# Row-by-row top-nine steps for the second image of a two-stage MoE and channel-attention kernel

## The chip, the core and the metric

The kernel runs on one core of a Trainium2 chip. The metric is device time in microseconds of one execution; lower is better. TensorE (PE) multiplies, VectorE (DVE) and GpSimd (POOL) do elementwise and reducing work, ScalarE (ACT) copies, scales and evaluates functions, and SyncE issues most DMAs. The engines run side by side and hand work to each other through semaphores.

## The reference, cut to what matters

The input is two images of 256 channels by 256 positions. A first residual stage is a group norm and a mixture of eight experts; the change does not touch it. The second stage is this, per image, on the group-normed `xt`:

```python
q, k, v = split(xt @ w_qkv.T)                       # each 256 channels x 256 positions
scores = einsum('bdn,ben->bde', q, k) * SCALE       # 256 x 256: channel against channel
mask = top 9 of each row of scores, plus the diagonal
attn = softmax(where(mask, scores, -inf))
out = einsum('bde,ben->bdn', attn, v)
x = x + out @ w_proj.T + b_proj
```

## The kernel before, in words

Every engine has its own instruction list, written out by hand in a block of its own, and semaphores with waits order the lists against each other. An engine takes its list strictly in order, so a wait holds everything behind it on that engine.

Products are formed in three passes to reach full accuracy: each operand is split into a high part and a low remainder, and PE adds high by high, high by low and low by high. So most tensors exist as `..._hi` and `..._lo`, and each low part is made on DVE, POOL or ACT from the whole value and its high part.

In the attention stage a 256-row matrix is two blocks of 128 rows. `b` is the image, `t` (or `dt`, `et`) the block, and `r = 2*b + t`. For each image the steps are:

- PE: `qk` (q and k), `v_mm` (v, block by block), `score_mm` (scores), `weigh` (the projection weights by the attention, into `pt_bank`), `project` (that result by v). ACT copies the high parts out; `leave_rest` and `qk_rest` on PE subtract a high part in the bank, so that ACT can copy the low part out.
- DVE: `mark_eight` finds the eight largest scores of each row and overwrites them with a marker, `mark_ninth` finds the ninth by a maximum over what is left (line 1192) and marks it (line 1196). POOL's `mark_diagonal` marks the diagonal (line 398). DVE's `keep_top` multiplies the marked places with the exponentials from ACT, sums each row (line 1205) and takes the reciprocal (line 1210). Then `attn_high` scales block 0 on ACT (line 433, a helper for all copies) and block 1 on DVE (line 1216), and `attn_low` makes the remainders (line 1221 on DVE; for block 0 of image 0 `attn_whole` on line 405 and a subtraction on line 291, both on POOL).
- POOL: `v_low` (line 291) makes the low half of v for one block of one image; `negate_max` prepares the bias of the exponential.

Image 0 and image 1 are interleaved: PE works on one while the other passes through DVE, POOL and ACT. In the order of PE's list the end of the kernel is `score_mm(1)`, `v_mm(0, 1)`, `weigh(0)`, `v_mm(1, 1)`, `project(0)`, `weigh(1)`, `project(1)`; after that DVE adds bias and residual (`finish`, line 1234) and two queues store the result.

POOL's list from `mark_diagonal(0)` on is, before the change: `attn_whole(0, 0)`, `attn_low(0, 0)`, `negate_max(1)`, `v_low(0, 1)`, `v_low(1, 0)`, `mark_diagonal(1)`, `v_low(1, 1)`.

Of the kernel before, what the change touches and what calls it, by code (L numbers as in the profile page):

```python
# [46 lines left out]
LQK, LV, LP = 0, CT * 2 * C, CT * 3 * C  # L47
# [7 lines left out]
def build_program(nc, x, w_moe, w_gate, w_attn, bias, out, gate_rows):  # L55
# [3 lines left out]
    with ExitStack() as ctx:  # L59
# [74 lines left out]
        wl_hi = sb("wl_hi", [P, WL], F32R)  # L134
        wl_lo = sb("wl_lo", [P, WL], F32R)
# [8 lines left out]
        score8, score9, kept = (spent_gates[:, k, :, :] for k in range(3))  # L144
        best8 = sb("best8", [P, B * CT, 8])
        ninth = sb("ninth", [P, B * CT, 8])
        neg_max = sb("neg_max", [P, B * CT])
        expo = sb("expo", [P, B * CT, C])
        row_sum = sb("row_sum", [P, B * CT])
        row_inv = sb("row_inv", [P, B * CT])  # L150
# [132 lines left out]
        def _(pool):  # L283
# [103 lines left out]
            def v_low(b, et):  # L387
                pool.wait_ge(v_ready[b], et + 1)
                pool.wait_ge(v_hi_ready[b], et + 1)
                cols = slice(et * N, (et + 1) * N)  # L390
                low(v_lo[:, b, cols], v[:, b, cols], v_hi[:, b, cols], v_lo_ready[b])
# [10 lines left out]
            def attn_whole(b, t):  # L402
                r = CT * b + t
                pool.wait_ge(inv_ready, b + 1)
                nc.gpsimd.tensor_scalar(attn[:], kept[:, r, :], row_inv[:, r:r + 1], None, ALU.mult).then_inc(attn_ready, 1)

            def attn_low(b, t):
                r = CT * b + t
                pool.wait_ge(attn_ready, 1)
                pool.wait_ge(attn_hi_ready[t], b + 1)  # L410
                low(attn_lo[:, r, :], attn[:], attn_hi[:, r, :], attn_lo_ready[t])
# [9 lines left out]
            v_low(0, 0)  # L421
            mark_diagonal(0)
            attn_whole(0, 0)
            attn_low(0, 0)
            negate_max(1)
            v_low(0, 1)
            v_low(1, 0)
            mark_diagonal(1)
            v_low(1, 1)

# [1 line left out]
        def _(act):  # L432
# [155 lines left out]
                nc.scalar.activation(expo[:, r, :], s_bank[b][t][:, 0:C], ACT.Exp, bias=neg_max[:, r:r + 1],  # L588
                                     scale=SCALE).then_inc(expo_ready, 1)

            def attn_high(b):

                r = CT * b
                act.wait_ge(inv_ready, b + 1)
                copy(attn_hi[:, r, :], kept[:, r, :], scale=row_inv[:, r:r + 1]).then_inc(attn_hi_ready[0], 1)

            def pt_high(b, et):
                act.wait_ge(pt_ps, CT * b + et + 1)
# [17 lines left out]
            for n in range(NT):  # L616
                qk_low(1, n)
            v_high(1, 0)
            attn_high(0)
            v_high(0, 1)  # L620
            for et in range(CT):
                pt_high(0, et)
                exponent(1, et)
            for et in range(CT):
                pt_low(0, et)
            attn_high(1)
            v_high(1, 1)
            for et in range(CT):
                pt_high(1, et)
# [6 lines left out]
        def _(pe):  # L636
# [198 lines left out]
            def qk(b):  # L835

                for n in range(NT):
                    for k, (xx, w) in enumerate(((xn_hi, wl_hi), (xn_hi, wl_lo), (xn_lo, wl_hi))):
                        if n == NT - 1 and k == 2:
                            qk_rest(b, 0)  # L840
                        for t in range(CT):
                            if n == 0 and k == 0:
                                pe.wait_ge(xn_hi_ready[t], B + b + 1)
                            if n == 0 and k == 2:
                                pe.wait_ge(*((xn_lo_ready, B * CT + b + 1), (xn_lo_by_pool, b + 1))[t])
                            c = LQK + t * 2 * C
                            last = mm(qk_bank[b][n][:], xx[:, t, b, n * P:(n + 1) * P], w[:, c:c + 2 * C],  # L847
                                      start=(k == 0 and t == 0), stop=(k == 2 and t == CT - 1))
                    last.then_inc(qk_ps, 1)

            def v_mm(b, et):

# [26 lines left out]
                        if n == NT - 1:  # L879
                            last.then_inc(score_ps, 1)  # L880

            def weigh(b):

                def attn_pass(et, k, w, a):
                    for dt in (1, 0):
                        if et == 0 and k != 1:
                            pe.wait_ge((attn_lo_ready if k else attn_hi_ready)[dt], b + 1)
                        c = LP + dt * C
                        last = mm(pt_bank[b][et][:, 0:C], a[:, CT * b + dt, et * P:(et + 1) * P], w[:, c:c + C],  # L889
                                  start=(k == 0 and dt == 1), stop=(k == 2 and dt == 0))  # L890
                    return last

                attn_pass(0, 0, wl_hi, attn_hi)
                attn_pass(0, 1, wl_lo, attn_hi)
                attn_pass(1, 0, wl_hi, attn_hi)
                attn_pass(0, 2, wl_hi, attn_lo).then_inc(pt_ps, 1)
                attn_pass(1, 1, wl_lo, attn_hi)
                attn_pass(1, 2, wl_hi, attn_lo).then_inc(pt_ps, 1)

            def project(b):  # L900

# [27 lines left out]
            v_mm(1, 0)  # L929
            score_mm(1)  # L930
            v_mm(0, 1)
            weigh(0)
            v_mm(1, 1)
            project(0)
            weigh(1)
            project(1)

        @block.vector
        def _(dve):
# [243 lines left out]
                    nc.vector.match_replace(score8[:, r + t, :], best8[:, r + t, :], s_bank[b][t][:, 0:C],  # L1183
                                            NEG).then_inc(eight_marked[t], 1)

            def mark_ninth(b):

                r = CT * b
                for t in range(CT):
                    dve.wait_ge(eight_marked[t], b + 1)  # L1190
                dve.wait_ge(zeroed, 2)
                nc.vector.tensor_reduce(ninth[:, r:r + CT, 0], score8[:, r:r + CT, :], mybir.AxisListType.X,
                                        ALU.max).then_inc(ninth_ready, 1)
                dve.wait_ge(ninth_ready, b + 1)
                for t in range(CT):
                    nc.vector.match_replace(score9[:, r + t, :], ninth[:, r + t, :], score8[:, r + t, :],
                                            NEG).then_inc(ninth_marked, 1)

            def keep_top(b):

                for t in range(CT):
                    r = CT * b + t
                    dve.wait_ge(diag_marked, r + 1)
                    dve.wait_ge(expo_ready, r + 1)
                    nc.vector.scalar_tensor_tensor(out=kept[:, r, :], in0=score9[:, r, :], scalar=NEG,
                                                   in1=expo[:, r, :], op0=ALU.is_equal, op1=ALU.mult,
                                                   accum_out=row_sum[:, r:r + 1]).then_inc(kept_ready, 1)
                rows = slice(CT * b, CT * (b + 1))
                dve.wait_ge(kept_ready, CT * (b + 1))
                nc.vector.reciprocal(row_inv[:, rows], row_sum[:, rows]).then_inc(inv_ready, 1)  # L1210

            def attn_high(b):

                r = CT * b + 1
                dve.wait_ge(inv_ready, b + 1)
                ts_op(attn_hi[:, r, :], kept[:, r, :], row_inv[:, r:r + 1], None, ALU.mult).then_inc(attn_hi_ready[1], 1)

            def attn_low(b, t):
                r = CT * b + t
# [37 lines left out]
            qk_low(1)  # L1257
            norm_parts(2, 1)
            mark_eight(0)
            mark_ninth(0)  # L1260
            keep_top(0)
            attn_high(0)
            attn_low(0, 1)
            mark_eight(1)
            mark_ninth(1)
            keep_top(1)
            attn_high(1)
            for t in (1, 0):
                attn_low(1, t)
            dve.wait_ge(bias_in, 16)  # L1270
            finish(0)
# [36 lines left out]
```

## Time and profile before

| | |
|---|---|
| median of 3 runs | 103.25 us (103.21 to 103.44) |
| the profiled execution | 103.69 us |
| its span, first to last instruction | 102.0 us |
| PE busy | 95.9 us, 94% of the span |
| DVE busy | 74.3 us, 73% |
| ACT busy | 54.0 us, 53% |
| POOL busy | 48.5 us, 48% |
| chain that ended last, by engine | PE 84%, DVE 6%, DMA 3%, POOL 2% |
| granted TensorE clock | 1.0 of full speed |

The times in the rows are microseconds from the span's start. A line number is that of the kernel before. The profile names the chain that ended last by following each instruction back to what released it; a share of it is time on which the end depended. What lies around the span, 1.7 us here, belongs to the execution's time but holds no instruction of the program.

### The profile page before, as it was taken

How to read it: one execution, taken by the hardware profiler on the slowest of the kernel's cores; microseconds unless marked ns; L12 is line 12 of the kernel's file. 1: busy time of each engine (PE TensorE's matmuls, PEld its weight loads, DVE VectorE, ACT ScalarE, POOL GpSimd, SP SyncE). 2: the span in 40 equal slices, each digit the busy share in tenths (PEclk: the TensorE clock that was granted, in tenths of full speed). 3: DMA queues.
4: the chain of work that ended last, by engine and by line, in shares of the span. 5: the costliest groups of instructions: out<-in, count | busy, mean ns of one | idle time of the engine just before them, and what ended most of it. 6: DMA issues, size and time to landing. Idle time of an engine off the chain costs nothing.

```text
span 102.0 us, 1731 instructions
## 1 busy us (share of the span) xinstructions
PE 95.9 (94%) x537; PEld 80.7 (79%) x537; DVE 74.3 (73%) x192; ACT 54.0 (53%) x119; POOL 48.5 (48%) x77
## 2 busy tenths in 40 slices
PE   5985999999999999999999999999999999999890
PEld 3765878778888888788888889899999788899770
DVE  1599458699769688758758455579487999998971
ACT  5139681546561755583483471834332955878430
POOL 6405695990236532733743734684222225468110
DMA  2799940064898003601950000000000000000033
GB/s 59 236 272 374 421 184 0 3 157 165 214 357 355 0 0 46 269 0 45 364 215 0 0 0 0 0 0 6 0 0 3 0 0 0 6 0 0 0 103 103
DMA packets 3336, 10.09 MB, mean 99 GB/s; under 512 B 632, under 2 KB 1656, under 8 KB 3200
## 3 DMA queue, kind: packets, MB, share of 16 engines
q1 hardware_dynamic: 3040, 9.73, 28.0%
q10 hardware_dynamic: 288, 0.26, 0.8%
q8 instruction: 4, 0.07, 0.3%
q14 instruction: 4, 0.03, 0.1%
HBM read 9.45 MB, written 0.54 MB: 98 GB/s over the span
## 4 chain that ended last, share of the span: by engine, by line
PE 84%; DVE 6%; DMA 3%; POOL 2%; issue 1%; ACT 1%; DVEq 0%; SPq 0%; POOLq 0%
PE bank L671 42%; PE bank L758 22%; PE bank L847 6%; PE bank L865 3%; PE bank L697 3%; DMA x_sb<-x 3%; PE bank L858 2%; PE bank L889 2%; PE bank L911 1%; POOL v_lo L291 1%; DVE stats_by_col L957 1%; PE bank L828 1%; PE bank L726 1%; DVE centred L1008 0%; DVE expo L1234 0%
## 5 line engine op out<-in xcount | busy, mean ns | idle before, releaser
L291 POOL TENSOR_TENSOR w_lo<-w_raw,w_hi 128x256 fp32r<-128x256 f32 (+1 forms) x31 | 31.8, 1049 | 27.6 <-ACT w_hi L433 24.4
L433 ACT ACTIVATE h_hi<-h 128x512 fp32r<-128x512 f32 (+1 forms) x18 | 10.5, 585 | 25.8 <-DVE h L1065 25.8
L671 PE MATMUL bank<-xn_lo,w_hi 128*128 128x512 f32 (+1 forms) x68 | 19.7, 371 | 0.0
L671 PE MATMUL bank<-xn_hi,w_lo 128*128 128x512 f32 (+1 forms) x68 | 19.6, 369 | 0.0
L671 PE MATMUL bank<-xn_hi,w_hi 128*128 128x512 f32 (+1 forms) x68 | 19.6, 369 | 0.0
L1056 DVE TENSOR_TENSOR ungated<-gelu,bank 128x512 f32<-128x512 f32 (+1 forms) x18 | 11.3, 627 | 9.4 <-ACT gelu L477 4.8
L1065 DVE TENSOR_TENSOR h<-ungated,gates 128x512 f32<-128x512 f32 (+1 forms) x18 | 15.5, 866 | 0.4
L954 DVE TENSOR_TENSOR h_lo<-h,h_hi 128x512 fp32r<-128x512 f32 (+1 forms) x16 | 10.5, 658 | 6.3 <-ACT h_hi L433 6.2
L433 ACT ACTIVATE w_hi<-w_raw 128x512 fp32r<-128x512 f32 (+1 forms) x32 | 14.9, 509 | 0.1
L671 PEld LDWEIGHTS bank<-xn_hi,w_lo 128*128 128x128 f32 x68 | 12.2, 188 | 2.5 <-POOL w_lo L291 0.2
L671 PEld LDWEIGHTS bank<-xn_hi,w_hi 128*128 128x128 f32 x68 | 12.2, 188 | 2.3
L671 PEld LDWEIGHTS bank<-xn_lo,w_hi 128*128 128x128 f32 x68 | 12.1, 188 | 2.2
L477 ACT ACTIVATE gelu<-bank 128x512 f32<-128x512 f32 (+1 forms) x18 | 9.7, 537 | 4.7 <-PE bank L671 4.3
L758 PE MATMUL bank<-h_hi,w_hi 128*128 128x256 f32 (+1 forms) x44 | 11.2, 336 | 0.0
L758 PE MATMUL bank<-h_lo,w_hi 128*128 128x256 f32 (+1 forms) x44 | 11.1, 333 | 0.0
L758 PE MATMUL bank<-h_hi,w_lo 128*128 128x256 f32 (+1 forms) x44 | 11.0, 331 | 0.0
L758 PEld LDWEIGHTS bank<-h_hi,w_hi 128*128 128x128 f32 x44 | 7.6, 189 | 1.1
L758 PEld LDWEIGHTS bank<-h_hi,w_lo 128*128 128x128 f32 x44 | 7.5, 189 | 0.9
L758 PEld LDWEIGHTS bank<-h_lo,w_hi 128*128 128x128 f32 x44 | 7.5, 189 | 0.8
L642 PE MATMUL bank<-still 128*128 128x256 bf16 x34 | 5.9, 357 | 1.2 <-DVE still L1024 1.2
L288 POOL TENSOR_TENSOR rstd<-variance,minus_half 128x2 f32<-128x2 f32 x4 | 2.9, 720 | 8.7 <-DVE variance L1003 6.1
L642 PEld LDWEIGHTS bank<-still 128*128 128x128 bf16 x34 | 4.3, 128 | 2.6 <-DVE still L1024 1.2
(156 smaller groups left out, 145.6 us busy)
## 6 DMA issues: line engine op xcount, KB each, us to landing
w_raw<-w_moe SPq DMA_DIRECT2D x7, 768.0 KB, 6.5
gates<-gate_rows SPq DMA_DIRECT2D x3, 512.0 KB, 5.0
wl_raw<-w_attn SPq DMA_DIRECT2D x1, 1024.0 KB, 10.0
x_sb<-x SPq DMA_DIRECT2D x4, 128.0 KB, 2.8
w_raw<-w_moe SPq DMA_DIRECT2D x1, 512.0 KB, 4.5
w_raw<-w_moe SPq DMA_DIRECT2D x1, 256.0 KB, 3.5
out<-expo SPq DMA_DIRECT2D x2, 128.0 KB, 1.7
out<-expo ACTq DMA_DIRECT2D x2, 128.0 KB, 1.7
```

Source lines behind the costliest of these rows:

```text
L291: nc.gpsimd.tensor_tensor(out_, whole, hi.bitcast(F32), ALU.subtract).then_inc(s, 1)
L433: copy = lambda out_, in_, **k: nc.scalar.activation(out_, in_, ACT.Copy, **k)
L477: nc.scalar.activation(gelu[:, f, cols], a_ps[f][:, cols], ACT.Gelu).then_inc(gelu_ready, 1)
L642: mm(into[:, 0:N], still[:, 0:P], still[:, 0:N], start=True, stop=True)
L671: last = mm(ps[:, cols], w, xx, start=(k == 0 and t == 0), stop=(k == 2 and t == CT - 1))
L697: return mm((a_ps, b_ps)[m][0][:, image(b)], w[:, 0, col:col + P], xx[:, t, b, :], start=(k == 0 and b == 0 and t == 0), stop=(k == 2 and ...
L758: done = mm(into(t), w[:, s, c:c + P], hh[:, s, f, cols], start=(t in first and k == 0), stop=(last and k == 2), skip_group_check=True)
L847: last = mm(qk_bank[b][n][:], xx[:, t, b, n * P:(n + 1) * P], w[:, c:c + 2 * C], start=(k == 0 and t == 0), stop=(k == 2 and t == CT - 1))
L865: return mm(s_bank[b][dt][:, 0:C], q[:, b, n, dt * P:(dt + 1) * P], kk[:, b, n, C:2 * C], **flags)
L954: tt_op(out_, whole, hi.bitcast(F32), ALU.subtract).then_inc(s, 1)
L1056: tt_op(ungated[:, s, f, cols], gelu[:, f, cols], b_ps[f][:, cols], ALU.mult).then_inc(ungated_ready, 1)
L1065: tt_op(h[:, f, cols], ungated[:, s, f, cols], gates[:, bass.ds(e * T + cols.start, cols.stop - cols.start)], ALU.mult).then_inc(h_ready, 1)
```

## The change

Five edits, four of them for image 1 alone.

1. `mark_ninth(1)` and `keep_top(1)` are done block by block: the maximum over 128 x 512 becomes two over 128 x 256, each followed by the marking of its block; the kept exponentials, the row sum and the reciprocal of block 0 come ahead of those of block 1. `inv_ready` counts 2 after block 0 of image 1 and 3 after block 1.
2. `attn_high` of image 1 is done on ACT for both blocks, each when its own reciprocal is there; DVE's line 1216 remains for image 0. DVE's `attn_low` of image 1 goes by blocks 0, 1 instead of 1, 0.
3. `weigh(1)` becomes `last_weigh`: first the four products with the high half of block 0, then, for each output block, the two products with the high half of block 1 and the two with the low halves. `weigh(0)` is `first_weigh` with the order it had.
4. `v_low(1, 0)` moves on POOL from the place ahead of `mark_diagonal(1)` to the place between `attn_whole(0, 0)` and `attn_low(0, 0)`.
5. In `qk(1)` the product `qk_rest(1, 0)` moves from ahead of the last two products of q and k to behind them.

```diff
@@ POOL @@
             attn_whole(0, 0)
+            v_low(1, 0)
             attn_low(0, 0)
             negate_max(1)
             v_low(0, 1)
-            v_low(1, 0)
             mark_diagonal(1)
             v_low(1, 1)
@@ ACT @@
+            def attn_high(b, t):
+                r = CT * b + t
+                act.wait_ge(inv_ready, r if b else 1)
+                copy(attn_hi[:, r, :], kept[:, r, :], scale=row_inv[:, r:r + 1]).then_inc(attn_hi_ready[t], 1)
...
-            attn_high(0)
+            attn_high(0, 0)
...
                 pt_low(0, et)
-            attn_high(1)
+            for t in range(CT):
+                attn_high(1, t)
             v_high(1, 1)
@@ PE @@
-                        if n == NT - 1 and k == 2:
+                        if n == NT - 1 and k == 2 and b == 0:
                             qk_rest(b, 0)
...
                     last.then_inc(qk_ps, 1)
+                if b:
+                    qk_rest(b, 0)
...
+            def attn_mm(b, et, k, dt, **flags):
+                w, a = ((wl_hi, attn_hi), (wl_lo, attn_hi), (wl_hi, attn_lo))[k]
+                c = LP + dt * C
+                return mm(pt_bank[b][et][:, 0:C], a[:, CT * b + dt, et * P:(et + 1) * P], w[:, c:c + C], **flags)
...
+            def last_weigh():
+
+                def attn_pass(et, k, dt):
+                    if k != 1:
+                        pe.wait_ge((attn_lo_ready if k else attn_hi_ready)[dt], 2)
+                    return attn_mm(1, et, k, dt, start=(k == 0 and dt == 0), stop=(k == 2 and dt == CT - 1))
+
+                for et in range(CT):
+                    for k in range(2):
+                        attn_pass(et, k, 0)
+                for et in range(CT):
+                    for k, dt in ((0, 1), (1, 1), (2, 0), (2, 1)):
+                        last = attn_pass(et, k, dt)
+                    last.then_inc(pt_ps, 1)
@@ DVE @@
-            def mark_ninth(b):
+            def mark_ninth(b, rows):
                 r = CT * b
-                for t in range(CT):
+                for t in rows:
                     dve.wait_ge(eight_marked[t], b + 1)
                 dve.wait_ge(zeroed, 2)
-                nc.vector.tensor_reduce(ninth[:, r:r + CT, 0], score8[:, r:r + CT, :], mybir.AxisListType.X,
-                                        ALU.max).then_inc(ninth_ready, 1)
-                dve.wait_ge(ninth_ready, b + 1)
-                for t in range(CT):
+                nc.vector.tensor_reduce(ninth[:, r + rows[0]:r + rows[-1] + 1, 0], score8[:, r + rows[0]:r + rows[-1] + 1, :],
+                                        mybir.AxisListType.X, ALU.max).then_inc(ninth_ready, 1)
+                dve.wait_ge(ninth_ready, b + rows[0] + 1)
+                for t in rows:
                     nc.vector.match_replace(score9[:, r + t, :], ninth[:, r + t, :], score8[:, r + t, :],
...
-            def keep_top(b):
+            def keep_top(b, rows):
-                for t in range(CT):
+                for t in rows:
...
-                rows = slice(CT * b, CT * (b + 1))
-                dve.wait_ge(kept_ready, CT * (b + 1))
-                nc.vector.reciprocal(row_inv[:, rows], row_sum[:, rows]).then_inc(inv_ready, 1)
+                cols = slice(CT * b + rows[0], r + 1)
+                dve.wait_ge(kept_ready, r + 1)
+                nc.vector.reciprocal(row_inv[:, cols], row_sum[:, cols]).then_inc(inv_ready, 1)
...
             mark_eight(1)
-            mark_ninth(1)
-            keep_top(1)
-            attn_high(1)
-            for t in (1, 0):
+            for t in range(CT):
+                mark_ninth(1, (t,))
+            for t in range(CT):
+                keep_top(1, (t,))
+            for t in range(CT):
                 attn_low(1, t)
```

## Rows read from the trace of the kernel before

**Rows 1.** Chain that ended last, 92 to 98 us: start, us, engine, what.

```profile
92.36 1.17 POOL v_lo L291 x2
...
95.37 0.36 DVE attn_hi L1216
...
95.78 1.78 PE bank L889 x12
```

**Rows 2.** Timeline of PE: start, us, instruction, count [idle before and releaser].

```profile
92.06 0.40 PE L889 MATMUL bank<-wl_hi,attn_lo 128*128 128x256 f32 x2
...
95.16 0.28 PE L911 MATMUL bank<-v_hi,pt_lo 128*128 128x256 f32 x1
95.78 0.54 PE L889 MATMUL bank<-wl_hi,attn_hi 128*128 128x256 f32 x2 [0.34 <-DVE attn_hi L1216]
...
96.63 0.45 PE L889 MATMUL bank<-wl_hi,attn_lo 128*128 128x256 f32 x2
```

**Rows 3.** Timeline of POOL, same columns.

```profile
87.92 0.79 POOL L398 TENSOR_SCALAR_AFFINE_SELECT gates<-gates 128x256 f32<-128x256 f32 x2 [1.01 <-DVE gates L1196]
89.64 1.09 POOL L405 TENSOR_SCALAR attn<-gates,row_inv 128x256 f32<-128x256 f32 x1 [0.93 <-DVE row_inv L1210]
91.11 0.75 POOL L291 TENSOR_TENSOR attn_lo<-attn,attn_hi 128x256 fp32r<-128x256 f32 x1 [0.38 <-ACT attn_hi L433]
91.94 0.22 POOL L418 TENSOR_SCALAR neg_max<-best 128x2 f32<-128x2 f32 x1
92.36 1.44 POOL L291 TENSOR_TENSOR v_lo<-v,v_hi 128x256 fp32r<-128x256 f32 x2 [0.21 <-ACT v_hi L433]
93.75 0.76 POOL L398 TENSOR_SCALAR_AFFINE_SELECT gates<-gates 128x256 f32<-128x256 f32 x2
```

**Rows 4.** Timeline of DVE, same columns.

```profile
87.36 0.41 DVE L1196 MATCH_REPLACE8 gates<-ninth,gates 128x256 f32<-128x256 f32 x1
...
91.75 0.41 DVE L1183 MATCH_REPLACE8 gates<-best,bank 128x256 f32<-128x256 f32 x1
92.25 0.69 DVE L1192 TENSOR_REDUCE ninth<-gates 128x2 f32<-128x512 f32 x1
...
93.06 0.41 DVE L1196 MATCH_REPLACE8 gates<-ninth,gates 128x256 f32<-128x256 f32 x1
...
93.45 0.41 DVE L1196 MATCH_REPLACE8 gates<-ninth,gates 128x256 f32<-128x256 f32 x1
94.19 0.60 DVE L1205 SCALAR_TENSOR_TENSOR gates<-gates,expo 128x256 f32<-128x256 f32 x1 [0.33 <-POOL gates L398]
...
94.71 0.42 DVE L1205 SCALAR_TENSOR_TENSOR gates<-gates,expo 128x256 f32<-128x256 f32 x1
...
95.17 0.17 DVE L1210 RECIPROCAL row_inv<-row_sum 128x2 f32<-128x2 f32 x1
...
95.76 0.88 DVE L1221 SCALAR_TENSOR_TENSOR attn_lo<-gates,row_inv,attn_hi 128x256 fp32r<-128x256 f32 x2
```

**Rows 5.** Timeline of ACT, same columns.

```profile
89.42 0.60 ACT L433 ACTIVATE qk_lo<-bank 128x512 fp32r<-128x512 f32 x1 [0.17 <-PE bank L828]
...
90.18 0.39 ACT L433 ACTIVATE v_hi<-bank 128x256 fp32r<-128x256 f32 x1
...
93.40 0.49 ACT L588 ACTIVATE expo<-bank,neg_max 128x256 f32<-128x256 f32 x1
93.80 0.66 ACT L433 ACTIVATE pt_lo<-bank 128x256 fp32r<-128x256 f32 x2
95.37 0.51 ACT L433 ACTIVATE attn_hi<-gates,row_inv 128x256 fp32r<-128x256 f32 x1 [0.92 <-DVE row_inv L1210]
```

**Rows 6.** Line 984, a shorter reduction: ns min/median/max, first and last start.

```profile
L984 DVE TENSOR_REDUCE sums<-turned x2: 286/287/288, 5.7 to 81.4; 128x8 f32<-128x128 f32 x2
```

**Rows 7.** DVE and POOL in an expert: columns of rows 2.

```profile
37.61 0.69 DVE L954 TENSOR_TENSOR h_lo<-h,h_hi 128x512 fp32r<-128x512 f32 x1 [0.36 <-ACT h_hi L433]
...
37.96 0.95 POOL L291 TENSOR_TENSOR w_lo<-w_raw,w_hi 128x256 fp32r<-128x256 f32 x1 [1.60 <-ACT w_hi L433]
```

More of the change, by code:

```diff
@@ L589, in exponent @@
                                      scale=SCALE).then_inc(expo_ready, 1)
[L591 to L595, printed above, removed]
+            def attn_high(b, t):
+                r = CT * b + t
+                act.wait_ge(inv_ready, r if b else 1)
+                copy(attn_hi[:, r, :], kept[:, r, :], scale=row_inv[:, r:r + 1]).then_inc(attn_hi_ready[t], 1)
             def pt_high(b, et):
@@ L880, in score_mm, with first_weigh, attn_pass @@
                             last.then_inc(score_ps, 1)
-            def weigh(b):
-                def attn_pass(et, k, w, a):
+            def attn_mm(b, et, k, dt, **flags):
+                w, a = ((wl_hi, attn_hi), (wl_lo, attn_hi), (wl_hi, attn_lo))[k]
+                c = LP + dt * C
+                return mm(pt_bank[b][et][:, 0:C], a[:, CT * b + dt, et * P:(et + 1) * P], w[:, c:c + C], **flags)
+            def first_weigh():
+                def attn_pass(et, k):
                     for dt in (1, 0):
                         if et == 0 and k != 1:
[L887 to L890, printed above, removed]
-                    return last
[L893 to L898, printed above, removed]
+                            pe.wait_ge((attn_lo_ready if k else attn_hi_ready)[dt], 1)
+                        last = attn_mm(0, et, k, dt, start=(k == 0 and dt == 1), stop=(k == 2 and dt == 0))
+                    return last
+                attn_pass(0, 0)
+                attn_pass(0, 1)
+                attn_pass(1, 0)
+                attn_pass(0, 2).then_inc(pt_ps, 1)
+                attn_pass(1, 1)
+                attn_pass(1, 2).then_inc(pt_ps, 1)
+            def last_weigh():
[10 more added lines that the diff above has]
+                    last.then_inc(pt_ps, 1)
             def project(b):
@@ L931, in _ @@
             v_mm(0, 1)
-            weigh(0)
+            first_weigh()
             v_mm(1, 1)
             project(0)
-            weigh(1)
+            last_weigh()
             project(1)
@@ L1207, in keep_top, with attn_high @@
                                                    accum_out=row_sum[:, r:r + 1]).then_inc(kept_ready, 1)
-                rows = slice(CT * b, CT * (b + 1))
-                dve.wait_ge(kept_ready, CT * (b + 1))
-                nc.vector.reciprocal(row_inv[:, rows], row_sum[:, rows]).then_inc(inv_ready, 1)
[L1212 to L1216, printed above, removed]
+                cols = slice(CT * b + rows[0], r + 1)
+                dve.wait_ge(kept_ready, r + 1)
+                nc.vector.reciprocal(row_inv[:, cols], row_sum[:, cols]).then_inc(inv_ready, 1)
+            def attn_high():
+                dve.wait_ge(inv_ready, 1)
+                ts_op(attn_hi[:, 1, :], kept[:, 1, :], row_inv[:, 1:2], None, ALU.mult).then_inc(attn_hi_ready[1], 1)
             def attn_low(b, t):
@@ L1259, in _ @@
             mark_eight(0)
-            mark_ninth(0)
-            keep_top(0)
-            attn_high(0)
+            mark_ninth(0, (0, 1))
+            keep_top(0, (0, 1))
+            attn_high()
             attn_low(0, 1)
             mark_eight(1)
-            mark_ninth(1)
-            keep_top(1)
-            attn_high(1)
-            for t in (1, 0):
+            for t in range(CT):
[3 more added lines that the diff above has]
+            for t in range(CT):
                 attn_low(1, t)
```

## The prediction

> **What bounds the kernel now.** I read the page first: PE is busy for nearly the whole span, so the end moves only if PE's list gets shorter or PE waits less. The change takes no product off PE, so the question is where PE waits in the attention stage. The chain that ended last answers it [rows 1]. Up to 91.5 us it is all PE. Then it leaves PE for POOL (two low halves of v, then the marking of the diagonal), passes through DVE and returns to PE only at 95.78, where the weighing of image 1 starts. PE's timeline [rows 2] shows the same gap from the other side: PE finishes the projection of image 0 with a product that starts at 95.16, could issue its next at 95.28, and stands idle for 0.34 us by the profile. Of the 12 products of that weighing the first pair takes 0.54 us and the pair with the low halves 0.45 where an undisturbed pair takes 0.40. So the low halves, ready at 95.76 + 0.88 = 96.64 on DVE [rows 4], hold PE once more. That time, 96.64, is what I follow: all that comes after it (a last product, the copy of `pt_hi`, the projection, the final addition, the store) is unchanged work in unchanged order, so the end moves by as much as the last low half of the attention of image 1.
>
> Within the chain POOL is late for a plain reason. The marks of block 0 are ready on DVE at 93.06 + 0.41 = 93.47, yet POOL starts the diagonal only at 93.75, because the two low halves of v, 1.44 us together from 92.36, are in front [rows 3, 4]. DVE then waits, begins the kept products at 94.19, and has both reciprocals at 95.17 + 0.17 = 95.34 [rows 4].
>
> **The row steps on DVE (edit 1).** The last mark of the eight ends at 91.75 + 0.41 = 92.16, and the reduction waits until 92.25 for it [rows 4]. The new first reduction needs only the marks of block 0, so it follows without a wait; successive instructions on DVE overlap by a little (the two markings of the ninth start 0.39 apart though each takes 0.41 and loads its values first), so I put it at 92.10. Its price is not in the trace. A reduction over 512 elements takes 0.69 us [rows 4], one over 128 takes 0.287 [rows 6]; the line through both gives 0.42 for 256. The bounds are 0.29 and 0.69, and I take 0.42, between two rows of the same kind of instruction. A marking starts 0.12 us after its reduction ends (92.25 + 0.69 = 92.94, then 93.06). So: block 0 reduced 92.10 to 92.52, marked 92.64 to 93.05; block 1 reduced from 92.97 to 93.39, marked 93.51 to 93.92. Block 0 is ready 0.42 us sooner than before, block 1 0.06 later (93.86 before).
>
> **POOL (edit 4).** `attn_whole` ends at 89.64 + 1.09 = 90.73, and the copy that `v_low(1, 0)` needs ends at 90.18 + 0.39 = 90.57 [rows 3, 5], so the moved low half costs its own 0.72 us there with no wait: 90.73 to 91.45. `attn_low(0, 0)` follows with 0.75 and ends at 92.20, where it ended at 91.86. Queued behind it are the negated maximum (0.08 + 0.22, to 92.50) and `v_low(0, 1)` (0.72, to 93.22). The exponentials that need the negated maximum move little: that of block 1 started at 93.40 and ended at 93.89 [rows 5], and block 0's comes in front of it. With the delay of PE below added, that is 94.04 and about 93.55. Then the diagonal of block 0, wanted from 93.05 on, runs 93.22 to 93.62 (about 0.40 each: two take 0.79 and 0.76). The diagonal of block 1 starts 0.15 after its marks, as in image 0, where the marks ended at 87.36 + 0.41 = 87.77 and POOL started at 87.92: 94.07, and alone it would end at 94.47.
>
> **What waits for the later `attn_low(0, 0)`.** PE, in `first_weigh`. Before, the product with this low half was the second of the pair at 92.06, so at 92.18 [rows 2]. Now it can start at 92.20 + 0.05 = 92.25, and a pair that had to wait costs up to 0.14 more than another (0.54 against 0.40). I put PE's delay at 0.15 us, between 0.07 and 0.21. It passes to `v_mm(1, 1)`, `project(0)` and ACT's copies between them, so PE is free for the weighing of image 1 at 95.43 instead of 95.28. What hides this is PE's own wait at 95.78; without that cover it would cost its 0.15 in full.
>
> **The kept products (edit 1 again), and a collision.** DVE is free for block 0 at about 93.84, and diagonal and exponential are there. The instruction takes 0.42 us [rows 4], so 94.26. But the diagonal of block 1 wants to start on POOL at 94.07, in the middle of it. Two rows bound what this costs. A kept product that started at 94.19, just after the second diagonal, took 0.60, and finished 0.28 after that diagonal (93.75 + 0.76 = 94.51). And POOL's 256-wide subtraction at 37.96, started while DVE's two-input instruction of 37.61 to 38.30 was running, took 0.95 instead of 0.72 to 0.75, so 0.2 more for 0.34 of overlap [rows 3, 7]. So whoever starts second loses. Here DVE starts first by 0.23 us and the overlap is 0.19: the diagonal loses between 0 and 0.19, and I take 0.15, which puts its end at 94.62. Block 0's reciprocal needs 0.04 + 0.17, so 94.47. Block 1: kept product 94.66 to 95.08 (0.04 after the diagonal, as at 94.19), reciprocal 95.12 to 95.29.
>
> The Trainium skill (page "SBUF — State Buffer", section "Who interferes with whom") says of this that DVE and GpSimd share a pair of ports under an exclusive lock, so that the loser is fully blocked and does not merely slow down. The row at 94.19 agrees: its last 0.28 us lie behind the diagonal's end. By that rule the diagonal would start at 94.26 and end at 94.66, and the sum would be 0.26 us instead of 0.30.
>
> **Both high halves on ACT (edit 2).** ACT's earlier work ends at 93.80 + 0.66 = 94.46 [rows 5], some 94.61 with PE's delay, so block 0's high half starts at about 94.5 and ends at 95.0. It is off the path, since PE is free only at 95.43. Block 1's starts 0.03 after its reciprocal, 95.32, and takes 0.51 [rows 5] where DVE took 0.36 [rows 1]: 95.83. This edit alone costs 0.15 on the path; it frees DVE, which makes the low half of block 0 meanwhile. Block 1's low half then runs from 95.86 for 0.48 us (the pair took 0.88, the second one 0.40 after the first) and is done at 96.34.
>
> **Products in order of arrival (edit 3).** From 95.43 four products at 0.12 us use block 0's high half, to 95.90; block 1's high half can be used from 95.83 + 0.05 = 95.88. Three more, to 96.26; the next needs the last low half, at 96.34 + 0.05 = 96.39. PE thus has 0.13 us to spare, and behind this product four remain, as many as before.
>
> **`qk_rest` (edit 5).** PE's work is the same. ACT gets the second half of q and k about 0.3 us sooner, but behind it ACT waits for PE's other rest product anyway (0.17 us at 89.42 [rows 5]); I count nothing. If that cover were gone it would be at most those 0.17 us.
>
> **The sum.** 96.64 - 96.34 = 0.30 us. The profiled execution took 103.69 us, a span of 102.0 and 1.7 around it; it would take 103.39. The median of the runs is 103.25, 0.44 below it, and the forecast for the median is 103.25 - 0.30 = 102.95. About 0.2% (0.2 us) is what a measurement of this kernel can tell from no change.
>
> **The rivals.**
>
> *No collision.* The diagonal loses nothing and ends at 94.47; block 1's kept product starts at 94.51, 0.15 earlier. That gives 0.45, or 102.80. The row at 37.96 speaks against it. Chance 0.10.
>
> *The collision goes the other way, no measurable change.* Should DVE come to block 0's kept product after the diagonal of block 1 has started, the product ends 0.28 after that diagonal, at 94.75, as the row at 94.19 did. Then the reciprocal until 94.96, block 1's kept product until about 95.32, 0.24 later than summed. That leaves 0.06: 103.19. It needs block 0 to be late by 0.23 us, through its exponential or diagonal, and the sum has both 0.2 us early. The page named above describes the same. Chance 0.14.
>
> *PE becomes the bound.* If PE's delay in `first_weigh` is 0.4 to 0.55 instead of 0.15, the weighing runs into it, the 0.13 to spare is used up and 0.03 to 0.18 of the gain is left, about 103.15. Chance 0.08.
>
> *Slower, by the moved low half of v.* The same place, further on. Each 0.1 us by which `attn_low(0, 0)` ends later than 92.20 delays PE by 0.1. From 92.63 on, so for a PE delay over 0.58, the end is later than before. For it: that POOL work has taken up to 0.95 and 1.09 us instead of some 0.75 beside DVE [rows 3, 7]; two such losses of 0.2 and 0.35 would make PE 0.70 late, a result of about 103.37. Against it: between 90.7 and 92.2 DVE takes its maxima and marks from the score banks, and the subtraction at 91.11 beside them took a plain 0.75. Chance 0.06.
>
> *The split does not shorten the reduction.* Were each of the two reductions as dear as the whole, 0.69, block 1 would be 0.54 later and the end 0.24 later, 103.49; the gain is gone at 0.57 each. The line of rows 4 and 6 speaks against it. Chance 0.05.
>
> **How the numbers follow.** The forecast itself, 102.95, has 0.57, with a range of its own of 102.85 to 103.04. Faster by over 0.2%: forecast and no collision, 0.67. Within 0.2%: the turned collision and the bound on PE, 0.22. Slower: 0.11. The range for 8 in 10 takes in no collision below, with 0.1 for what the trace can't show, and the turned collision above: 102.70 to 103.25. It leaves out the two slower cases.
>
> **What would show it.** In the profile after: line 1192's successors near 0.42 us; the marks of block 0 ending near 93.05; the diagonal of block 1 longer than 0.40; the kept product of block 0 at 0.42 and starting near 93.84; ACT's two high halves of image 1 starting near 94.5 and 95.32; the last low half done near 96.34; PE waiting for it and not for the first high half; `attn_low(0, 0)` ending near 92.20 and PE's pair behind it late by 0.15. The prediction is wrong if the last low half isn't about 0.3 us earlier, or if the end doesn't follow it.

## The result, and the profile after

| | before | after |
|---|---|---|
| median of 15 runs | 103.44 us | 102.99 us |
| ratio, 95% interval | | 0.9953 (0.9939 to 0.9967) |
| the profiled execution | 103.69 us | 103.38 us |
| its span | 102.0 us | 101.6 us |
| from the start of image 1's q and k to the last additions | 14.07 us | 13.50 us |

The kernel became faster by 0.45 us, by the interval 0.34 to 0.63. The last line of the table is read from the two traces; differences of such stretches are formed before rounding, so 0.56 here. The stages ahead, which the change leaves alone, took 0.24 us longer in the profiled execution after (q and k of image 1 start at 85.10 instead of 84.86), as they vary from one execution to the next, so times after are compared from that start on. A repetition of the changed kernel gave the same 13.50.

The chain that ended last, after, answers to [rows 1] (start, us, engine, what):

```profile
90.90 0.71 PE bank L860 x6
91.61 0.82 PE bank L887 x7
92.43 0.01 issue
92.44 0.85 PE bank L887 x5
...
95.82 1.42 PE bank L887 x12
```

POOL, DVE and the wait ahead of image 1's weighing are gone from this part of it. The one wait that it shows here is inside the weighing of image 0, at 92.43. (PE's weight loads also wait some 0.2 us for ACT at 90.15, for the low half of q and k, and at 97.24, for the copy of `pt_hi`; both are about as long in the kernel before.) PE's timeline, after, against [rows 2]:

```profile
92.15 0.67 PE L887 MATMUL bank<-wl_hi,attn_lo 128*128 128x256 f32 x2
...
95.54 0.28 PE L931 MATMUL bank<-v_hi,pt_lo 128*128 128x256 f32 x1
95.66 0.28 PE L887 MATMUL bank<-wl_hi,attn_hi 128*128 128x256 f32 x1
...
96.37 0.40 PE L887 MATMUL bank<-wl_hi,attn_lo 128*128 128x256 f32 x2
```

The pair at 92.15 takes 0.67 instead of 0.40: that is PE's wait for the later low half, some 0.28 us. The weighing of image 1 follows the last product of image 0 without a gap, and its pair with low halves takes a plain 0.40: PE waits for none of them. How close it came shows in the weight loads (PEld), which take in the attention and run ahead of their products:

```profile
96.25 0.31 PEld L887 LDWEIGHTS bank<-wl_hi,attn_lo 128*128 128x128 f32 x2
```

The second load of this pair starts at 96.37 (96.25 + 0.31 - 0.19), and the last low half is ready at 96.31, as shown below. POOL after, against [rows 3]:

```profile
91.64 0.74 POOL L291 TENSOR_TENSOR attn_lo<-attn,attn_hi 128x256 fp32r<-128x256 f32 x1
...
93.46 0.40 POOL L398 TENSOR_SCALAR_AFFINE_SELECT gates<-gates 128x256 f32<-128x256 f32 x1
94.10 0.48 POOL L398 TENSOR_SCALAR_AFFINE_SELECT gates<-gates 128x256 f32<-128x256 f32 x1 [0.24 <-DVE gates L1216]
96.49 0.74 POOL L291 TENSOR_TENSOR v_lo<-v,v_hi 128x256 fp32r<-128x256 f32 x1 [1.91 <-ACT v_hi L433]
```

DVE after, against [rows 4]:

```profile
91.85 0.41 DVE L1203 MATCH_REPLACE8 gates<-best,bank 128x256 f32<-128x256 f32 x1
92.18 0.40 DVE L1212 TENSOR_REDUCE ninth<-gates 128x1 f32<-128x256 f32 x1
...
93.54 0.41 DVE L1216 MATCH_REPLACE8 gates<-ninth,gates 128x256 f32<-128x256 f32 x1
93.89 0.42 DVE L1225 SCALAR_TENSOR_TENSOR gates<-gates,expo 128x256 f32<-128x256 f32 x1
...
94.61 0.43 DVE L1225 SCALAR_TENSOR_TENSOR gates<-gates,expo 128x256 f32<-128x256 f32 x1
...
95.25 1.06 DVE L1240 SCALAR_TENSOR_TENSOR attn_lo<-gates,row_inv,attn_hi 128x256 fp32r<-128x256 f32 x2
```

The two reductions take 0.40 and 0.41, the kept product of block 0 is at its plain 0.42, and the diagonal at 94.10, which starts before that product has ended, takes 0.48 instead of 0.40. The last low half is done at 96.31, which is 11.21 us after the start of q and k; before it was 11.78 (96.64 - 84.86). So it came 0.57 sooner, where 0.30 was forecast. Of these 0.57, 0.14 were there already when the eight maxima were marked (92.26 after, 7.16 from the start, against 7.30). That part comes from nothing the prediction had counted. PE's weight loads show it. Before (PE's products and ACT's copy first, then the loads):

```profile
87.19 0.47 PE L828 MATMUL bank<-qk_hi,neg_ident 128*128 128x512 f32 x1
87.50 0.63 PE L847 MATMUL bank<-wl_hi,xn_lo 128*128 128x512 f32 x2
...
86.45 0.60 ACT L433 ACTIVATE qk_hi<-bank 128x512 fp32r<-128x512 f32 x1 [1.06 <-PE bank L847]
...
87.16 0.19 PEld L828 LDWEIGHTS bank<-qk_hi,neg_ident 128*128 128x128 f32 x1 [0.25 <-issue]
87.27 0.42 PEld L847 LDWEIGHTS bank<-wl_hi,xn_lo 128*128 128x128 f32 x2
...
88.88 0.19 PEld L828 LDWEIGHTS bank<-qk_hi,neg_ident 128*128 128x128 f32 x1
```

and after:

```profile
87.67 0.19 PEld L828 LDWEIGHTS bank<-qk_hi,neg_ident 128*128 128x128 f32 x1
87.90 0.42 PEld L860 LDWEIGHTS bank<-xn_hi,wl_hi 128*128 128x128 f32 x2
...
88.96 0.19 PEld L828 LDWEIGHTS bank<-qk_hi,neg_ident 128*128 128x128 f32 x1
```

Before, the load for the rest product started after 0.25 us of idle time and only 0.03 us ahead of its product; after, it starts 0.23 ahead (87.67, product at 87.90). The profile names no releaser, but in PE's list the load stands behind the wait for ACT's copy, which ended at 87.05, 0.11 ahead of the load. The product itself is recorded as starting in time, at 87.19, but the next one started only 0.31 us later, where a product of this size takes 0.23; the second rest product lost the same. After, the steps take 0.23 and 0.24.

### The profile page after: what moved, and what is told of

Its sections match the earlier page's. It is cut to its first block, busy times and chain, and to the rows that moved or that the text cites. A ratio compares the mean times of both kernels' runs of the same rounds, so it can differ in the third digit from the quotient of the medians.

```text
span 101.6 us, 1734 instructions
## 1 busy us (share of the span) xinstructions
PE 96.5 (95%) x537; PEld 81.1 (80%) x537; DVE 74.2 (73%) x193; ACT 54.4 (54%) x120; POOL 48.7 (48%) x77
## 4 chain that ended last, share of the span: by engine, by line
PE 88%; DVE 4%; DMA 3%; SPq 1%; issue 1%; DVEq 0%
PE bank L671 42%; PE bank L758 22%; PE bank L847 6%; PE bank L867 3%; PE bank L887 3%; PE bank L697 3%; DMA x_sb<-x 3%; PE bank L860 3%; PE bank L931 3%; SPq L248 1%; PE bank L828 1%; PE bank L726 1%; DVE centred L1028 0%; DVE expo L1253 0%; PE bank L744 0%
## 5 line engine op out<-in xcount | busy, mean ns | idle before, releaser
L642 PE MATMUL bank<-still 128*128 128x256 bf16 x34 | 6.7, 392 | 1.2 <-DVE still L1044 1.2
```

The lines of the kernel that those rows point to most:

```text
L642: mm(into[:, 0:N], still[:, 0:P], still[:, 0:N], start=True, stop=True)
```

## The experiments

Each of the five edits is undone by itself in the changed kernel, two are made by themselves in the kernel before, and four kernels follow questions that came up. "Stretch" is the time from the start of image 1's q and k to the last additions, from one trace each.

| run | kernel | ratio to before (95%) | stretch, us |
|---|---|---|---|
| | before | 1 | 14.07 |
| | after | 0.9953 (0.9939 to 0.9967) | 13.50 |
| e1_rest_back | after, edit 5 undone | 0.9962 (0.9947 to 0.9977) | 13.60 |
| e2_rest_only | before, edit 5 alone | 0.9981 (0.9961 to 1.0) | 13.94 |
| e3_vlow_back | after, edit 4 undone | 0.9991 (0.997 to 1.0013) | 13.89 |
| e4_vlow_only | before, edit 4 alone | 0.9992 (0.9975 to 1.0009) | 13.97 |
| e5_rows_joined | after, edit 1 undone | 0.9987 (0.9967 to 1.0008) | 13.98 |
| e6_weigh1_old | after, edit 3 undone | 0.9972 (0.9953 to 0.9991) | 13.80 |
| e7_hi_on_dve | after, edit 2 undone for block 1 | 1.0006 (0.9993 to 1.0019) | 14.10 |
| e8_vlow_after | after, `v_low(1, 0)` one place back | 0.9979 (0.9961 to 0.9996) | 13.77 |
| e9_weigh0_order | after, weighing of image 0 reordered | 0.9943 (0.9922 to 0.9964) | 13.47 |
| e10_hi_dve_gate | e7 with `v_low(1, 1)` held back | 0.9953 (0.9937 to 0.997) | 13.60 |
| e11_split0_rest | a further version | 0.9932 (0.9908 to 0.9955) | 13.36 |
| e12_after_again | after | 0.9953 (0.9932 to 0.9974) | 13.50 |

### Edit 5: undone, and alone

```diff
-                        if n == NT - 1 and k == 2 and b == 0:
+                        if n == NT - 1 and k == 2:
                             qk_rest(b, 0)
...
-                if b:
-                    qk_rest(b, 0)
```

> The changed kernel with edit 5 undone: the product qk_rest(1, 0) stands ahead of the last two products of q and k again. Theory: in the kernel before, PE's weight load for each of the two rest products of image 1 waited for ACT's copy (loads at 87.16 and 88.88 instead of directly behind the one in front), which stretched the step to the next product from 0.23 to 0.31 us each time; edit 5 took both waits away, 0.16 us on PE in front of the scores. Then undoing it puts the two steps of 0.31 back, the first maximum of image 1 starts 0.1 to 0.15 later, PE's wait in the weighing of image 0 shrinks from 0.28 to about 0.12, and the time is 0.05 to 0.15 us above the changed kernel: 0.30 to 0.40 below the kernel before (ratio 0.996 to 0.997). Rival, as predicted: edit 5 is worth nothing, and the ratio stays at 0.9953, with steps of 0.23.

The run e2_rest_only makes edit 5 alone, the reverse of this diff, in the kernel before.

> The kernel before with edit 5 alone. Theory: both steps behind the rest products take 0.23 instead of 0.31, the scores of image 1 are done 0.16 us earlier, DVE's first maximum of image 1 starts about 0.15 earlier, the two low halves of v on POOL, which wait for ACT's copy of v, move 0.13 earlier too, and the end is 0.10 to 0.15 us earlier (ratio 0.9985 to 0.999). Rival: hidden behind ACT's other waits, so no change, ratio 1.000.

PE in the run with the edit undone:

```profile
86.27 0.62 PE L847 MATMUL bank<-wl_lo,xn_hi 128*128 128x512 f32 x2
86.74 0.47 PE L828 MATMUL bank<-qk_hi,neg_ident 128*128 128x512 f32 x1
87.05 0.62 PE L847 MATMUL bank<-wl_hi,xn_lo 128*128 128x512 f32 x2
```

Two products take 0.47 us (86.27 to 86.74), 0.23 each; from the rest product to the next it is 0.31 again, and the stretch is 0.10 longer. Alone, in the kernel before, the edit makes it 0.13 shorter. The ratios agree, though 0.9962 against 0.9953 would not tell on its own. PE's wait in the weighing of image 0 is 0.13 us in e1_rest_back and 0.28 after: what edit 5 gives PE ahead of the scores is spent again there, and its gain reaches the end through DVE, whose maxima start sooner.

### Edit 4: undone, alone, and one place further back

```diff
             attn_whole(0, 0)
-            v_low(1, 0)
             attn_low(0, 0)
             negate_max(1)
             v_low(0, 1)
+            v_low(1, 0)
             mark_diagonal(1)
```

> The changed kernel with edit 4 undone: v_low(1, 0) stands ahead of mark_diagonal(1) again. Theory: PE's wait of 0.28 us in the weighing of image 0 goes away, but the diagonal of block 0 starts near 93.8 instead of 93.46, the kept product of block 0 runs into the diagonal of block 1 and ends 0.28 after it, and the last low half is done about 0.35 us later than in the changed kernel (96.65 instead of 96.31 on its scale): the gain shrinks to about 0.1 us (ratio near 0.999). Rival: PE's own list is the bound now, so that taking its 0.28 us away outweighs the late diagonal: ratio 0.9953 or lower.

> The kernel before with edit 4 alone. Theory: the diagonals no longer queue behind v_low(1, 0), but that of block 1 starts only 0.15 after its marks, 0.09 us earlier than before, and both kept products still wait for it, as the second kept product and the one reciprocal come after both: gain about 0.1 us (ratio 0.999). PE waits 0.1 to 0.15 us in the weighing of image 0, hidden by its later wait. Rival: the queue on POOL was the whole delay, so the first diagonal's 0.28 us come back in full: ratio 0.997.

In e8_vlow_after, `v_low(1, 0)` stands between `attn_low(0, 0)` and `negate_max(1)`.

> The changed kernel with v_low(1, 0) one place further back on POOL, behind attn_low(0, 0). Theory: PE's wait in the weighing of image 0 is gone, but everything behind on POOL is 0.2 to 0.25 later, so the diagonal of block 0 ends only when that of block 1 is about to start, and the kept product of block 0 starts second: it should take about 0.6 us, end 0.28 behind the diagonal of block 1, and the diagonal should keep its 0.40. The last low half is done about 0.3 us later, ratio 0.998. Rival: PE is the bound over the whole stage, its wait was 0.28 us, and the time falls: ratio 0.993.

Alone the edit is worth 0.09 us, by the trace, as its ratio is not clear of noise; undone in the changed kernel it costs 0.39. The difference is a collision of a kept product with the second diagonal, which the edit removes in the changed kernel and leaves when it is alone (the product takes 0.63 in e4_vlow_only). DVE and POOL in e8_vlow_after:

```profile
93.66 0.64 DVE L1225 SCALAR_TENSOR_TENSOR gates<-gates,expo 128x256 f32<-128x256 f32 x1 [0.19 <-POOL gates L398]
```

```profile
93.22 0.80 POOL L398 TENSOR_SCALAR_AFFINE_SELECT gates<-gates 128x256 f32<-128x256 f32 x2
```

The kept product starts at 93.66, when the second diagonal is running, takes 0.64 and ends at 94.30, 0.28 behind the diagonals (93.22 + 0.80 = 94.02). In e3_vlow_back it is the same, 0.59. PE's wait in the weighing of image 0 was gone in both, and both were slower: it is not that wait alone that sets the end.

### Edit 1 undone

```diff
-            for t in range(CT):
-                mark_ninth(1, (t,))
-            for t in range(CT):
-                keep_top(1, (t,))
+            mark_ninth(1, (0, 1))
+            keep_top(1, (0, 1))
```

ACT waits for the one reciprocal in `attn_high` then.

> The changed kernel with edit 1 undone: for image 1 one reduction over both blocks, both markings, both kept products and one reciprocal again; the other four edits stay. Theory: both blocks' marks come at the same time as in the kernel before (the two orders end equally late), so the kept product of block 0 starts about 0.25 later and runs into the diagonal of block 1 (0.6 us instead of 0.42), and both high halves queue on ACT behind one reciprocal, 0.4 us apart. The last low half ends about 0.45 us later than in the changed kernel, and the gain over the kernel before shrinks to 0.05 to 0.15 us (ratio near 0.999). Rival: the gain came from the order on POOL and PE, so most of it stays, ratio below 0.997.

```profile
93.79 0.63 DVE L1225 SCALAR_TENSOR_TENSOR gates<-gates,expo 128x256 f32<-128x256 f32 x1 [0.19 <-POOL gates L398]
...
95.56 0.88 DVE L1240 SCALAR_TENSOR_TENSOR attn_lo<-gates,row_inv,attn_hi 128x256 fp32r<-128x256 f32 x2 [0.58 <-ACT attn_hi L433]
```

0.47 us of the stretch and nearly all of the ratio go. The kept product collides again (0.63), and DVE waits 0.58 us for ACT.

### Edit 3 undone

```diff
-            last_weigh()
+            first_weigh(1)
```

> The changed kernel with edit 3 undone: the weighing of image 1 takes its twelve products in the order of image 0, block 1 first. Theory: PE then waits for ACT's second high half (done 10.69 us after the start of image 1's q and k in the changed kernel) and starts at 10.75 instead of 10.56; the first output block is complete after eight products, not before about 11.97, so its copy starts near 12.0 instead of 11.70 and the end is 0.25 to 0.30 us later (ratio 0.9975 to 0.998). Rival, the last low half alone sets the end: it is still done at 11.21, so that nothing changes, ratio 0.9953.

PE's weight load, then its products:

```profile
95.44 0.30 PEld L887 LDWEIGHTS bank<-wl_hi,attn_hi 128*128 128x128 f32 x2 [0.22 <-ACT attn_hi L433]
...
95.44 0.51 PE L887 MATMUL bank<-wl_hi,attn_hi 128*128 128x256 f32 x2
...
96.26 0.40 PE L887 MATMUL bank<-wl_hi,attn_lo 128*128 128x256 f32 x2
```

The last low half is done as early as in the changed kernel (11.21 us from the start), and still the end is 0.30 later. The first product now needs ACT's second high half, so PE starts the weighing 0.19 later, and the pair behind that wait takes 0.51 instead of 0.40. The first output block is complete after eight products in either order, and the pair with the low halves takes a plain 0.40. So the end does not follow the last low half alone.

### Edit 2 undone for block 1, and what it protects

```diff
@@ ACT @@
-            for t in range(CT):
-                attn_high(1, t)
+            attn_high(1, 0)
             v_high(1, 1)
@@ DVE @@
                 keep_top(1, (t,))
+            attn_high(1)
```

> The changed kernel with edit 2 undone for block 1: DVE makes the second high half of image 1 behind its reciprocal, 0.35 us instead of ACT's 0.51, and both low halves follow on DVE. Theory: the high half is ready 0.15 sooner, but the low half of block 0 no longer runs beside it, so the last low half is done 0.12 us later; the product that needs it comes 0.12 after it is ready in the changed kernel, so the end stays within 0.05 us (ratio 0.995 to 0.996). Rival, as the prediction had it (PE waits for the last low half): 0.12 us slower, ratio 0.9965.

Both expectations were wrong: the whole gain is gone. DVE, then POOL, then PE of this run:

```profile
94.62 0.36 DVE L1235 TENSOR_SCALAR attn_hi<-gates,row_inv 128x256 fp32r<-128x256 f32 x1
94.89 1.38 DVE L1240 SCALAR_TENSOR_TENSOR attn_lo<-gates,row_inv,attn_hi 128x256 fp32r<-128x256 f32 x2
```

```profile
95.25 0.74 POOL L291 TENSOR_TENSOR v_lo<-v,v_hi 128x256 fp32r<-128x256 f32 x1 [1.33 <-ACT v_hi L433]
```

```profile
96.33 0.39 PE L886 MATMUL bank<-wl_hi,attn_lo 128*128 128x256 f32 x1 [0.34 <-DVE attn_lo L1240]
```

The two low halves take 1.38 us where they took 0.88 before [rows 4]. ACT, with one copy less, made the high half of v sooner, so POOL started `v_low(1, 1)` at 95.25, some 0.03 us ahead of the last low half, and that ended at 96.27, 0.28 behind POOL's 95.99. In the changed kernel the same instruction on POOL starts at 96.49, when DVE is done. The next run holds it back and changes nothing else.

```diff
             mark_diagonal(1)
+            pool.wait_ge(attn_lo_ready[1], 2)
             v_low(1, 1)
```

> The second high half of image 1 on DVE, as in the run of that name, but GpSimd's v_low(1, 1) also waits until the last low half of the attention is done. Theory: without this wait v_low(1, 1) started 0.04 us ahead of the last low half, because ACT, with one copy less, made its input sooner, and held it off until it was done itself (0.99 us instead of 0.48, ending 0.28 behind it). With the wait the last low half takes 0.48, ends 0.1 later than in the changed kernel, where PE has that much to spare, and the ratio goes back to 0.995 to 0.996. Rival: the order high, low, low on DVE is itself what costs, ratio stays near 1.000.

DVE, then PE's weight loads and products:

```profile
95.02 0.88 DVE L1241 SCALAR_TENSOR_TENSOR attn_lo<-gates,row_inv,attn_hi 128x256 fp32r<-128x256 f32 x2
```

```profile
95.71 0.43 PEld L887 LDWEIGHTS bank<-wl_hi,attn_lo 128*128 128x128 f32 x2
...
95.83 0.51 PE L887 MATMUL bank<-wl_hi,attn_lo 128*128 128x256 f32 x2
```

The collision is gone, the ratio is that of the changed kernel, and 0.50 of the 0.60 us of stretch are back. The remaining 0.10 is PE's wait: the low half comes 0.09 later, PE's pair takes 0.51 instead of 0.40. Here the expectation, that PE had it to spare, missed by this 0.1: it took the product's start as the time at which the low half is needed, and the weight load needs it 0.12 us sooner. The low half is done at 95.90 and its load starts at 95.95 (95.71 + 0.43 - 0.19), 0.05 behind; in the changed kernel it starts 0.06 behind without a wait, so PE had 0.01 us to spare.

### Is PE's wait in the weighing of image 0 on the path?

```diff
                 attn_pass(1, 0)
+                attn_pass(1, 1)
                 attn_pass(0, 2).then_inc(pt_ps, 1)
-                attn_pass(1, 1)
                 attn_pass(1, 2).then_inc(pt_ps, 1)
```

> The changed kernel with the weighing of image 0 reordered: the two products with the low weights of output block 1 go ahead of the two with the low half of the attention of output block 0, so that PE has 0.24 us of work in the place where it waits 0.28. Theory: PE comes to the weighing of image 1 up to 0.25 sooner, but the eighth product there needs the last low half, which DVE still finishes at about 11.21 us after the start of image 1's q and k; after a wait the pair behind costs 0.1 more, so the end moves by 0.05 us at most (ratio 0.995). Rival: the chain that ended last runs through PE alone, so PE is the bound and the wait comes back in full, ratio 0.9926.

PE's products, then the weight load of the second rest product:

```profile
91.71 0.67 PE L887 MATMUL bank<-wl_hi,attn_lo 128*128 128x256 f32 x4
...
92.92 0.71 PE L828 MATMUL bank<-pt_hi,neg_ident 128*128 128x256 f32 x2
...
93.25 0.19 PEld L828 LDWEIGHTS bank<-pt_hi,neg_ident 128*128 128x128 f32 x1 [0.25 <-ACT pt_hi L433]
```

The four products with low halves run through without the wait, but 0.71 us for the two rest products (0.48 otherwise) shows a new wait, for ACT's copy, and the weighing of image 1 starts only 0.04 sooner. The stretch is 0.03 shorter. The ratio alone, with its interval, does not exclude the rival that the wait comes back in full; the trace does. The run does not show what 0.28 us less on PE would give, as PE did not get them. It suggests that little was to be had without an earlier low half: the load for the last low half starts at 95.66, again 0.05 behind the low half (95.61).

### A further version

It adds three things to the changed kernel: the block-by-block steps for image 0 too, `qk_rest(1, 1)` ahead of all score products, and the order of e9_weigh0_order. The diff is cut: that order, the old place of `qk_rest(1, 1)` and the waits that count the reciprocals of image 0 are left out.

```diff
@@ DVE @@
-            mark_ninth(0, (0, 1))
-            keep_top(0, (0, 1))
+            for t in range(CT):
+                mark_ninth(0, (t,))
+            for t in range(CT):
+                keep_top(0, (t,))
@@ PE, score_mm @@
+                if b:
+                    qk_rest(b, 1)
                 for n in range(NT):
```

> The changed kernel with the row steps of image 0 done block by block as well (attn_whole and DVE's high half wait for both reciprocals), with qk_rest(1, 1) ahead of all score products of image 1, and with the weighing of image 0 in the order of the run before last. Theory: in image 0 the kept product of block 0 takes 0.42 instead of 0.63 and DVE reaches image 1 0.08 us sooner; the earlier rest product takes PE's wait for the low half of q and k (0.25 us) away, so that the scores are there in time; the end is 0.05 to 0.1 us below the changed kernel (ratio near 0.9945). Rival: a new collision on POOL, of the diagonal or of attn_whole with a kept product, takes the gain back, ratio 0.9953 or above.

> The changed kernel itself, on the same chip as the other three, to compare them with. Expected: ratio 0.9953 as measured, within 0.0015.

```profile
87.89 0.42 DVE L1227 SCALAR_TENSOR_TENSOR gates<-gates,expo 128x256 f32<-128x256 f32 x1
```

The kept product of image 0 no longer collides (0.63 in the changed kernel, 0.42 here). The stretch is 0.14 us shorter than that of the changed kernel, more than expected, and the last low half comes 0.12 sooner (11.08 us from the start). Which of the three additions gives this is not shown; the order of e9_weigh0_order alone gave 0.03. Timed on one chip the medians are 102.68 against 102.88 us, and 103.45 for the kernel before; the ratios 0.9932 and 0.9953 have intervals that overlap, so faster than before is measured, faster than the changed kernel rests on the trace.

## Why the prediction was right, and where its steps missed

The direction was right, and so was the mechanism on DVE and POOL. The time (102.99 against 102.95) was met in part by luck: the forecast starts from 103.25, the median of three runs, while 15 runs of the kernel before gave 103.44, and this 0.19 offsets a gain that was 0.45 instead of 0.30. The prediction's own sign of being wrong, a last low half that is not about 0.3 us earlier, did come, as it was 0.57 earlier; that the end follows it held (0.56). Five of the steps missed, in size or in kind.

*The row steps.* Right: 0.40 to 0.41 us per reduction against 0.42 taken from a line through two other sizes, the marks of block 1 done 1.69 us after those of the eight (1.76 forecast), the kept product plain. From the marks of the eight to the last low half the forecast had 4.18 us where before it took 4.48; it took 4.05. Of the 0.13 beyond the forecast the marks gave about half and the cheaper collision the rest.

*The collision.* Its direction was right, its price of 0.15 was 0.08: the diagonal took 0.48. The row at 37.96 [rows 7] held the smaller price: a loss of 0.2 for 0.34 of overlap is the overlap less 0.14, and the diagonal lost its overlap of 0.22 less 0.14. It ended at 94.58, 0.26 behind the kept product, as in the seven other runs in which it started second beside that product for 0.19 to 0.23 us. Where DVE started second, in e7_hi_on_dve and e8_vlow_after, its instruction ended 0.28 behind POOL's. The Trainium skill (page "SBUF — State Buffer", section "Who interferes with whom") has the loser fully blocked. Here the traces agree but for the loser's first 0.14 us (0.20 for the last low half): a diagonal held off from its start would have ended near 94.72. What happens in that time no run shows.

*`qk_rest`, counted at nothing.* This is the term that was mis-sized. The step looked at ACT and not at PE, whose weight load came late, by all signs for ACT's copy. It is worth 0.13 us alone and 0.10 in the changed kernel. The rows to see it were there: a step of 0.31 us behind a product whose neighbours are 0.23 apart.

*PE's delay.* 0.15 was forecast, with 0.07 to 0.21 as bounds, and 0.28 measured. Without edit 5 it is 0.13; with it PE arrives 0.15 sooner and waits that much longer.

*"PE waits for the last low half", with 0.13 us to spare.* It did not wait. PE came to its eighth product 11.39 us after the start of q and k (96.49 - 85.10), as forecast (96.26 - 84.86 = 11.40); the low half was there 0.27 sooner than forecast (11.21 against 11.48). What the step left out is the weight load, at 96.37, which needs the low half 0.12 ahead of the product. By it the two paths met within 0.01 us. So the copy of the first result moved by 0.56, as much as the low half, by a coincidence of two equal paths: make the low half 0.09 later (e10_hi_dve_gate) and PE waits; bring PE there 0.04 sooner (e9_weigh0_order) and only 0.03 comes back. The rival that PE becomes the bound had all but happened, at a gain larger than forecast and not through the long delay of PE that it named.

*Both high halves on ACT.* The prediction charged this edit 0.15 us on the path and credited it with a free DVE. Its main effect was not seen: it keeps ACT from making the high half of v early, and so keeps POOL's `v_low(1, 1)` out of the way of DVE's last low half. Undone, it costs all of the gain: 0.60 us of stretch, 0.50 of them by that collision.

The rivals on the slower side did not come about. The one of a collision the other way was made to happen in e8_vlow_after; it cost 0.27 us of stretch, against 0.24 forecast.

The forecast of 0.30 against some 0.45 measured, or 0.56 by the trace, is short by what edit 5 gave (0.10 to 0.13) and by what the row steps and the cheaper collision gave beyond their sum (0.13). Undoing single edits costs 0.10 to 0.60 us of stretch, 1.86 together: they are not shares of a sum, since each keeps another's wait or collision away.

## What to carry to other kernels

A product that is recorded as starting in time can still be late: look at the step to the next product and at the weight load, where a wait on PE shows first. The load is also the time by which an operand that it takes in is needed. When work is moved off an engine, follow what that engine then does sooner, and where its consumer will run; an instruction that starts earlier can get in the way of one on the path. When single edits are undone, expect the losses to add to more than the gain.

## What the runs showed of the hardware

A DVE instruction with two inputs in SBUF that started while GpSimd's subtraction or diagonal ran ended about 0.28 us after GpSimd's, whatever was left of that (0.31 to 0.71 us): the last low half took 0.99 us instead of 0.48 (the pair 1.38 instead of 0.88), kept products took 0.59 to 0.64 instead of 0.42. The other way round the diagonal ended 0.26 us after DVE's kept product, a loss of 0.08 for an overlap of 0.22. DVE instructions that mark or reduce, beside the same GpSimd work, took their plain 0.40 to 0.41. One pair fits neither:

```profile
89.96 0.58 DVE L1221 SCALAR_TENSOR_TENSOR attn_lo<-gates,row_inv,attn_hi 128x256 fp32r<-128x256 f32 x1
```

In the kernel before, this low half of image 0 started beside POOL's `attn_whole` (89.64 to 90.73 [rows 3]), lost only 0.10 and ended 0.19 ahead of it. DVE's `attn_high` of image 0 had started ahead of both, and no run takes the three apart.
